# The preparation phase of the cross attention, moved into the projection phase

**Profiler page.** How to read it: one execution, slowest core, us unless ns; L and a number is a source line. 1 busy time by engine, 2 the same in 40 slices (tenths; PEclk the granted TensorE clock), 3 DMA queues, 4 the chain that set the end, 5 groups by cost and what they waited for, 6 DMA issues and landing times. The chain is left out here.

```text
span 1703.3 us, 32952 instructions
## 1 busy us (share of the span) xinstructions
PE 1583.2 (93%) x13085; PEld 1114.7 (65%) x13085; DVE 1048.2 (62%) x2378; ACT 823.9 (48%) x1378; POOL 682.3 (40%) x613
## 2 busy tenths in 40 slices
PE   6955999999999999999999999999999479799997
PEld 3623777777777777777777777777777355544543
DVE  5543566565666656566665666666565457746886
ACT  7532545555555555555554555555444413344332
POOL 3121445353454535444453545445354417100222
PEclk9976999999999999999999999999999789897999
DMA  6875778787878879789887888978876300201110
GB/s 184 221 277 131 147 156 166 153 186 137 171 157 150 169 158 184 140 161 165 152 162 158 179 143 158 171 146 181 143 143 114 90 13 2 76 1 35 40 38 25
DMA packets 569114, 229.22 MB, mean 135 GB/s; under 512 B 516307, under 2 KB 555423, under 8 KB 566913
## 3 DMA queue, kind: packets, MB, share of 16 engines
q1 hardware_dynamic: 568961, 227.12, 64.7%
HBM read 68.63 MB, written 32.58 MB: 59 GB/s over the span
## 5 line engine op out<-in xcount | busy, mean ns | idle before, releaser
L813 POOL TENSOR_TENSOR prob_l<-prob,prob_h 128x768 f16<-128x768 f32 (+1 forms) x256 | 409.0, 1618 | 644.4 <-ACT prob_h L1040 644.4
L52 PE MATMUL U_bank<-ctx_h,probT_h 128*128 128x256 f16 (+1 forms) x1536 | 419.0, 273 | 0.2 <-DMA probT_l<-prob_l 0.2
L54 PE MATMUL U_bank<-ctx_h,probT_l 128*128 128x256 f16 (+1 forms) x1536 | 418.5, 272 | 0.0
L53 PE MATMUL U_bank<-ctx_l,probT_h 128*128 128x256 f16 (+1 forms) x1536 | 418.4, 272 | 0.0
L1109 DVE TENSOR_REDUCE maxes<-S 128x1 f32<-128x512 f32 (+1 forms) x384 | 261.6, 681 | 207.4 <-PE S L54 206.9
L1032 ACT ACTIVATE prob<-S,negmax 128x1508 f32<-128x1508 f32 x128 | 193.9, 1515 | 309.8 <-DVE negmax L1114 309.8
L52 PE MATMUL S<-ctxT_h,q_fold_h 128*128 128x512 f16 (+2 forms) x1024 | 323.0, 325 | 14.1 <-DMA ctxT_l<-ctx_l 8.4
L53 PE MATMUL S<-ctxT_l,q_fold_h 128*128 128x512 f16 (+2 forms) x1024 | 332.3, 325 | 0.0
L54 PE MATMUL S<-ctxT_h,q_fold_l 128*128 128x512 f16 (+2 forms) x1024 | 313.4, 325 | 0.0
L1040 ACT ACTIVATE prob_h<-prob 128x768 f16<-128x768 f32 (+1 forms) x256 | 198.4, 829 | 0.3
L54 PEld LDWEIGHTS U_bank<-ctx_h,probT_l 128*128 128x128 f16 (+1 forms) x1536 | 150.1, 98 | 17.7
(11 more groups left out here) (357 smaller groups left out, 3085.8 us busy)
## 6 DMA issues: line engine op xcount, KB each, us to landing
ctx_nat<-in_ctx SPq DMA_DIRECT2D x16, 1408.0 KB
skew_score_scratch<-rel_ext SPq DMA_DIRECT2D x32, 280.0 KB, 3.6
expert_f<-in_w SPq DMA_DIRECT2D x24, 256.0 KB, 3.3
kt_scratch<-KT SPq DMA_DIRECT2D x4, 1488.0 KB, 12.9
KT_b<-kt_scratch SPq DMA_DIRECT2D x16, 372.0 KB, 3.3
v_scratch<-v_out SPq DMA_DIRECT2D x11, 512.0 KB, 5.0
V_b<-v_scratch SPq DMA_DIRECT2D x16, 308.0 KB
rel_q<-skew_score_scratch SPq DMA_DIRECT2D x64, 77.0 KB, 2.6
```

What stands on the lines that cost most here:

```text
L52: pe.matmul(out, lh, rh, start=first, stop=False)
L53: pe.matmul(out, lh, rl, start=False, stop=False)
L54: return pe.matmul(out, ll, rh, start=False, stop=last)
L813: pool.tensor_tensor(lo[:, c], prob[:, c], hi[:, c], ALU.subtract).then_inc(psplit_lo, 1)
```

**Starting point.**

| what | value |
|---|---|
| median of 3 runs | 1703.7 us (1702.91 to 1707.85) |
| the profiled execution's own time | 1705.01 us |
| its span | 1703.3 us |
| PE busy | 1583.2 us, 93% of the span |
| DVE, ACT, POOL busy | 62%, 48%, 40% |

**Task.**

```python
q = heads(layernorm(x) @ Wq)                       # 16 heads of 64
ctx_t, ctx_i, ctx_a = ctx[:, :77], ctx[:, 77:93], ctx[:, 93:]     # ctx is 16 x 1601 x 256
text  = attention(q, ctx_t @ Wk, ctx_t @ Wv)       # with relative positions rel_k, rel_v
image = attention(q, ctx_i @ Wk_ip, ctx_i @ Wv_ip) * (tanh(alpha) + 1)
audio = attention(q, ctx_a @ Wk_ap, ctx_a @ Wv_ap) * (tanh(beta) + 1)
x = x + (text + image + audio) @ Wo + bo
```

**Change tried.** The phase `prepare` is gone. Its work, and the first part of `cross_attention`, stand in `project`:

- The loads of `Wk_ap`, `Wv_ap`, the first context, the relative rows and the gains are issued among the loads of the other weights. The query rows are loaded right after the store of the queries, for which SyncE now waits, before the stores of the keys.
- Behind each of value chunks 0 to 5 one sixth of the first context is split and turned; behind chunks 6 to 9 the audio key weights are turned and split and the query diagonals filled; behind chunk 10 `Wv_ap` is split (its low part by GpSimd) and the relative values. The 8 first folds follow the last chunk, in 3 banks in place of 5.
- Memory is shared to make room: the stored queries lie over the split and turned context and the folds (`Front`), `Wq` and `Wk` over the audio weights, the value chunks' buffers over `Wk_ip` and the turned x, the text and image context over `ctx_nat`.
- `OT` is zeroed by GpSimd at the start of `cross_attention`.

```diff
@@ project, SyncE
+            if n == 4:
+                sp.wait_ge(job_lo, Q)
+                context.load_first(sp)
...
         for s in range(2):
             sp.dma_start(scr["q"][s].rearrange("b p f -> p b f"), qT[s][:, :, :, :].rearrange("p b m q -> p b (m q)")).then_inc(q_stored, 16)
+        sp.wait_ge(q_stored, 32)
+        for b in range(2):
+            queries.load(sp, b)
...
             sp.dma_start(scr["v"][row:row + n, :], v_out[c % VB][0:n, :, :].rearrange("p s n -> p (s n)")).then_inc(v_stored[c % VB], 16)
             row += n
+            if c == 0:
+                sp.wait_ge(front.pad_zeroed, 2)
+            if c < NPREP:
+                sp.wait_ge(front.csplit_lo, c + 1)
+                for s in range(2):
+                    sp.dma_start_transpose(front.ctxT[s][:, 2 * c:2 * c + 2, :, :].rearrange("d c k j -> d (c k) j"),
+                                           front.ctx_s[s][:, 2 * c:2 * c + 2, :].rearrange("j c d -> j (c d)")).then_inc(front.ctxt_loaded[c // 2], 16)
@@ project, ScalarE, behind the jobs of chunk c
+            g = c - NPREP
+            if c == 0:
+                act.wait_ge(context.loaded, 32)
+                act.wait_ge(q_stored, 32)
+                act.wait_ge(front.pad_zeroed, 2)
+            if c < NPREP:
+                for ps, cs in ctx_chunks(c):
+                    ins = split_hi(act, front.ctx_s[0][ps, cs, :], context.nat[ps, cs, :], SA)
+                ins.then_inc(front.csplit_hi, 1)
+            elif g in range(PAIRS // 2):
+                act.wait_ge(wk_turned, g + 1)
+                src, dst = wk_job(g)
+                split_hi(act, dst[0], src, SW).then_inc(wk_hi, 1)
+            elif g == PAIRS // 2:
+                act.wait_ge(w_loaded["Wv_ap"], 16)
+                split_hi_in_place(act, audio.wv[0][:, :, :], staged[0][:, :, :], SW, (w_scaled, 6)).then_inc(w_hi, 1)
...
+        for p in range(PAIRS):
+            act.wait_ge(front.fold_ready, p + 1)
+            split_hi(act, front.qf[0][:, :, p, :], by_k(bank[:, FOLD_BANKS[p % 3], :]), SA / (SA * SW)).then_inc(front.fold_hi, 1)
@@ project, TensorE, behind the last chunk
+        pe.wait_ge(queries.ready, 4)
+        pe.wait_ge(wk_lo, PAIRS // 2)
+        for p in range(PAIRS):
+            if p >= len(FOLD_BANKS):
+                pe.wait_ge(front.fold_lo, p + 1 - len(FOLD_BANKS))
+            for k in range(KD):
+                mm = mm3(pe, bank[:, FOLD_BANKS[p % 3], k * P:(k + 1) * P], [w[:, p, k * P:(k + 1) * P] for w in audio.wkT],
+                         [q[:, p, :] for q in queries.tiles[0]])
+            mm.then_inc(front.fold_ready, 1)
@@ perceiver_layer
-            phase(project, a, scr, x, ident)
-            OT = keep.sb("OT", [P, PAIRS, T])
...
-                phase(prepare, a, scr, OT, audio, rel, queries, context.load_first, ident)
-                phase(cross_attention, scr, OT, audio, rel, queries, context, ident)
+                rel, queries, front = RelativeTables(s), QueryDiagonals(s, scr["q"]), Front(s)
+                phase(project, a, scr, x, ident, audio, rel, queries, context, front)
+                OT = keep.sb("OT", [P, PAIRS, T])
+                phase(cross_attention, scr, OT, audio, rel, queries, context, front, ident)
```

More of the change, by code:

```diff
@@ new lines, with __init__, zero, load @@
+class RelativeTables:
+    def __init__(self, m):
+        self.kT = [m.sb(f"relkT_{n}", [P, NREL], F16) for n in "hl"]
+        self.far = m.sb("far", [P, 2, TXT])
+class QueryDiagonals:
+    def __init__(self, m, q):
+        self.tiles = [[m.sb(f"q_diag_{n}{i}", [P, PAIRS, P], F16) for n in "hl"] for i in range(2)]
+        self.rows = m.sb("q_rows", [P, 2, 2, PAIRS, NQ], F16)
+        self.q = q
+        self.zeroed = m.sem("q_diag_zeroed")
+        self.loaded = m.sem("q_rows_loaded")
+        self.ready = m.sem("q_diag_ready")
+    def zero(self, pool):
+        for parity in range(2):
+            for s in range(2):
+                pool.memset(self.tiles[parity][s][:, :, :], 0.0).then_inc(self.zeroed, 1)
+    def load(self, sp, b):
+        for s in range(2):
+            sp.dma_start(self.rows[:, b % 2, s, :, :].rearrange("p m q -> p (m q)"), self.q[s, b]).then_inc(self.loaded, 16)
+    def block(self, b, s, e):
+        h = slice(e * HD, (e + 1) * HD)
+        return self.tiles[b % 2][s][h, :, h], self.rows[h, b % 2, s, :, :]
@@ new lines, with __init__ @@
+class Front:
+    def __init__(self, m):
+        C, F = NCH * D, KD * PAIRS * P
+        whole = m.sb("front", [P, 2 * B * PAIRS * NQ], F16)
+        self.qT = [whole[:, s * B * PAIRS * NQ:(s + 1) * B * PAIRS * NQ].rearrange("p (b m q) -> p b m q", b=B, m=PAIRS) for s in range(2)]
+        self.ctx_s = [whole[:, s * C:(s + 1) * C].rearrange("p (c d) -> p c d", c=NCH) for s in range(2)]
+        self.ctxT = [whole[:, (2 + s) * C:(3 + s) * C].rearrange("p (c k j) -> p c k j", c=NCH, k=KD) for s in range(2)]
+        self.qf = [whole[:, 4 * C + s * F:4 * C + (s + 1) * F].rearrange("p (k m q) -> p k m q", k=KD, m=PAIRS) for s in range(2)]
+        self.pad_zeroed = m.sem("ctx_pad_zeroed")
+        self.fold_ready, self.fold_hi, self.fold_lo = m.sem("fold_ready"), m.sem("fold_hi"), m.sem("fold_lo")
+        self.ctxt_loaded = [m.sem(f"ctxT_loaded{n}") for n in range(SB)]
+        self.csplit_hi, self.csplit_lo = m.sem("csplit_hi"), m.sem("csplit_lo")
@@ L144, in project, with by_k, ctx_chunks @@
+def by_k(bank):
+    return bank[:, 0:KD * P].rearrange("p (k q) -> p k q", k=KD)
+def ctx_chunks(j):
+    if 2 * j + 2 < NCH:
+        return [(slice(0, P), slice(2 * j, 2 * j + 2))]
+    return [(slice(0, P), slice(2 * j, 2 * j + 1)), (slice(0, TAIL), slice(2 * j + 1, 2 * j + 2))]
+def project(nc, m, a, scr, x, ident, audio, rel, queries, context, front):
+    qT = front.qT
     xn = m.sb("xn_a", [P, TT, D])
     xnT = [m.sb(f"xnT_a{s}", [P, KD, T], F16) for s in "hl"]
-    ctx_ti = m.sb("ctx_ti", [TI, B, D])
+    ctx_ti = context.nat[0:TI, :, :]
@@ L150, in project @@
     names = ["Wq", "Wk", "Wk_ip", "Wv", "Wv_ip"]
-    W = {n: [m.sb(f"{n}_{s}", [P, KD, INNER], F16) for s in "hl"] for n in names}
+    W = {n: [m.sb(f"{n}_{s}", [P, KD, INNER], F16) for s in "hl"] for n in names[2:]}
+    W["Wq"] = [w[:, :, :].rearrange("p m d -> p (m d)").rearrange("p (k n) -> p k n", k=KD) for w in audio.wkT]
+    W["Wk"] = audio.wv
+    loads = names + ["Wk_ap", "Wv_ap"]
     VB = 4
     KT = m.sb("KT", [P, B, 2, PAIRS, TI], F16)
-    v_out = [m.sb(f"v_out{i}", [P, 2, INNER], F16) for i in range(VB)]
+    v_out = W["Wk_ip"] + [t[:, :, :] for t in xnT]
+    k_rows = m.sb("relk_rows", [NREL, 2, HD])
+    v_rows = m.sb("relv_rows", [NREL, HD])
+    v_heads = m.sb("relv_heads", [NREL, 2, INNER], F16)
+    far_e = [m.sb(f"far{e}", [P, 2, TXT]) for e in range(2)]
+    zeros = m.sb("zeros", [P, 4 * PAD])
     bank = m.ps("bank_a", [P, 8, 512])
@@ L160, in project @@
     ctx_loaded = m.sem("ctx_ti_loaded")
-    w_loaded = {n: m.sem(f"{n}_loaded") for n in names}
+    w_loaded = {n: m.sem(f"{n}_loaded") for n in loads}
     w_hi = m.sem("w_hi")
@@ L184, in _ @@
         sp.dma_start(x[:, :, :], a["x"].rearrange("(t b) q d -> (b q) t d", b=2)).then_inc(x_loaded, 16)
-        for n, name in enumerate(names):
+        for n, name in enumerate(loads):
             if n >= 2:
@@ L191, in _ @@
                     sp.dma_start(ctx_ti[rows, :, :], a["ctx"][:, rows, :].rearrange("b j d -> j b d")).then_inc(ctx_loaded, 16)
+            if n == 1:
+                for c in range(2):
+                    sp.dma_start(k_rows[:, c, :], a["rel_k"]).then_inc(k_loaded, 16)
+                sp.dma_start(v_rows[:, :], a["rel_v"]).then_inc(v_loaded, 16)
+                for c, ab in enumerate(("alpha", "beta")):
+                    sp.dma_start(audio.gains[:, c:c + 1], a[ab].rearrange("(a b) -> a b", a=1).broadcast_to([P, 1])).then_inc(ab_loaded, 16)
+                sp.wait_ge(zeros_made, 1)
+                for slot in range(4):
+                    sp.dma_start(scr["skew_p"][slot], zeros[:, :]).then_inc(pads_stored, 16)
+            if n == 4:
+                sp.wait_ge(job_lo, Q)
+                context.load_first(sp)
         sp.wait_ge(job_hi, K)
@@ L211, in _ @@
         sp.wait_ge(kt_stored, 64)
-        sp.wait_ge(q_stored, 32)
+        sp.wait_ge(relv_stored, 16)
+        sp.wait_ge(pads_stored, 64)
     @block.gpsimd
@@ L222, in _, with wk_job @@
             pool.tensor_tensor(W[names[n]][1][:, :, :], staged[n % 2][:, :, :], W[names[n]][0][:, :, :], ALU.subtract).then_inc(w_lo, 1)
+        pool.wait_ge(q_stored, 32)
+        for s in range(2):
+            pool.memset(front.ctx_s[s][96:P, NCH - 1, :], 0.0).then_inc(front.pad_zeroed, 1)
+        pool.wait_ge(front.pad_zeroed, 2)
+        for e in range(2):
+            pool.memset(far_e[e][:, :, :], 1.0).then_inc(far_ready, 1)
+        for e in range(2):
+            pool.wait_ge(far_ready, 2)
+            below, above = far_e[e][:, 0, :], far_e[e][:, 1, :]
```

(85 more changed lines are left out.)

208 lines of the change are left out of this document (60 added, 148 removed).

**Forecast.** TensorE, at full clock, was taken to bound the untouched rounds from 180 us to the end of the cross attention. An exponential 25 us earlier plus 1 to 2 us gave 1703.7 - 26.5, about 1677 us, range 1667 to 1691.

**After the run.** Run time went down by 0.9%.

| | before | after |
|---|---|---|
| median | 1703.7 us | 1688.45 us (1688.41 to 1691.41, 3 runs) |
| ratio of the times, after to before | | 0.991, 95% interval 0.988 to 0.9939 |
| span of the profiled execution | 1703.3 us | 1686.7 us |
| last conversion of a value part ends (VectorE) | 108.0 us | 129.0 us |
| first exponential starts | 154.76 us | 139.36 us |

The kernel is 15.25 us faster, where 26.7 were forecast. The first exponential comes 15.4 us earlier. From the end of the values to that exponential there are now 10.3 us in place of 46.7, so 36.4 us have left that gap; but the values end 21.0 us later, and 36.4 - 21.0 = 15.4. Another 2.0 us are won up to the third exponential.

A forecast was written before the change was run, and what follows sets the result against it.

The forecast's parts named there:

- the preparation leaves the path and is not given back in the rounds: Between values' end (107.3 us) and first exponential (154.76): all leaves the path if it fits; front savings reach the end in full.
- the second round, at full clock earlier, gives 1 to 2 us more: After the first exponential: the second round runs at full clock earlier and adds 1 to 2 us of gain.
- a share of context or weights fits behind each chunk: Value stretch: 2.6 us a chunk, conversions take ScalarE about 1.2, so one sixth of the context or one weight turn fits.
- I add 4 us for DMA: Value stretch: full DMA engines, later key stores and queued value stores free value buffers later; 4 us, phase end about 122.
- 11 us from the old end of the values to the end of the phase: After chunk 10: Wv_ap passes and relative values about 5 us, then chunk 11 and eight folds; phase closes near 118.
- 8 us from the end of the phase to the first exponential: After the phase: first scores at partly halved clock with their maxima, about 8 us; exponential about 130, 25 us earlier.
- The sum: Whole kernel: phase end about 122 us, first exponential about 130, total 1703.7 - 26.5, about 1677 us.
- The way to a slower kernel: Value stretch grows from 31 to over 80 us as transposes and stores slow each other; about 1712 us; slower 0.04.

**Why the prediction was right on the direction and put the gain 11 us too high.**

The main cause of the measured gain of 15.25 us: the context's twelve transposes and the rest of the preparation left the path to the first exponential, which starts at 139.36 us in place of 154.76. With the transposes alone put back bare behind the last value store, the first exponential starts at 154.39 and the kernel takes 1706.9 us, against 1706.2 for the kernel before on that chip. The main cause of what is missing: the values are converted in 12 chunks through four buffers, and chunk 4, the first to use a buffer again, waited 12.5 us in place of 6.3 for it, since its store came late behind query and key stores that SyncE issued 10 to 12.6 us later than before. With the loads of the query rows and of Wv_ap moved behind the fourth value store that wait was 4.6 us.

- **That the preparation leaves the path and is not given back in the rounds: right.** The third exponential is 17.4 us earlier, the last of the 128 also 17.4, the span 16.6.
- **That the second round, at full clock earlier, gives 1 to 2 us more: right.** From the first to the third exponential it takes 13.7 us in place of 15.7.
- **That a share of context or weights fits behind each chunk: right for ScalarE.** Its share takes 0.62 us and VectorE's 0.68; with the transposes taken out from between the value stores the values ran 0.5 us faster at most. What the prediction left out is TensorE's own work there: with the weight turns a chunk takes 3.0 us in place of 2.6 (with the transposes out of the way, the stores of chunks 8, 9 and 10 went out at 113.88, 116.90 and 119.94, and TensorE was busy throughout from 110 to 120 us).
- **"I add 4 us for DMA": the mechanism right, the term mis-sized, and this is the step that failed.** It was to hold the late buffers. Chunk 4 started 9.8 us later than before (90.81 to 100.57); 3.0 of these came from the front, 6.8 from the stores. The prediction named SyncE's wait for the query stores, but not the load of Wv_ap ahead of them, whose wait for its staging memory held the query stores themselves by 10 us. From chunk 4 to chunk 10 it took 17.2 us in place of 12.1, another 5.1: before, TensorE had run ahead during the short stall and the chunks caught up; now the stall was long, the granted clock 0.73 from 100 to 110 us, and the chunks carried more work. How these three share the 5.1 us no run parts. Together 11.9 us against the 4 allowed.
- **A value stretch that starts later than before: not in the sum, and it cost 3.0 us in the profiled run.** The first value conversion starts at 77.85 in place of 74.86. TensorE began to turn the text and image context 1.05 us later and took 4.29 us in place of 2.78, at a granted clock of 0.63 in place of 1.00. In seven traces of changed kernels these turns took 2.78 to 5.22 us, once at full clock; with the added small loads put one weight later they took 5.22. What decides it stays open.
- **11 us from the old end of the values to the end of the phase: right to 1 us, partly by luck.** From the first conversion of chunk 10 to the end of the phase it took 16.1 us (117.74 to 133.81), where the forecast comes to 15.1 (102.90, its start before, to 118). The low part of the relative values took 4.30 us in place of 1.22; three folds that could be converted in one go won part of it back.
- **8 us from the end of the phase to the first exponential, at a partly halved clock: 5.6 us here, and that is luck.** The granted clock was 1.00 in this stretch. In the one other trace with that clock it took 5.6 us too; in four traces in which the phase ended earlier the clock was 0.69 to 0.73 there, and it took 7.3 to 7.7 us.
- **The sum.** Forecast end of the phase 122 us, measured 133.8: 3.0 + (11.9 - 4) + 1.0 = 11.9 us. From there to the first exponential 2.5 us fewer than forecast, so it came 9.4 us late of the forecast 130. Of the other 2 us, 1.3 are that the profiled execution of the kernel before was that much above its median, the rest lies behind the rounds.
- **The way to a slower kernel, transposes and stores choking each other: refuted.** With the transposes moved behind all stores the wait ahead of chunk 4 was 12.7 us against 12.5. The price given for that way doesn't follow from its terms either: a value stretch 49 us longer, less the 30.5 us that the sum saves without its allowance for DMA, is about 1722 us and not 1712.

When both loads were moved behind the fourth value store, the relative values split earlier and the small loads put later, the kernel took 1682.1 us against 1707.4 for the kernel before on that chip, a gain of 25.2 us, near the forecast. The trace shows part of this: the first exponential starts 5.7 us earlier than in the kernel after. The other 4 us or so of the larger gain lie behind it or between the chips, and stay open. With the two loads moved and nothing else the first exponential came 3.8 us earlier, but the ratio to the kernel before (0.9873, interval 0.9857 to 0.989) still touches that of the change (0.991, 0.988 to 0.9939). In the run with all the moves 4.4 and 8.5 us of waiting for buffers remain, ahead of chunks 4 and 8. The second is mostly SyncE's own queue again: chunk 4 was converted at 94.9 us, its store was issued at 104.6, behind transposes and the moved loads, and landed 6.5 us later. How much of the waits would stay with fewer bytes to move no run shows, as none moved fewer.

**What to carry to other kernels.**

Hiding a phase behind another also adds its waits to every in-order engine of the host phase, the one that issues DMA above all. For each load that is moved forward, look at what its wait holds up behind it in the same program, and place it behind the stores that set buffers free. Where the DMA engines are already full, price the stretch by the first buffer that must come back, not by the busy time of the computing engines. Add up the issuing engine's own time as well: here SyncE issued without a pause for 30 us (79.6 to 110 us with both loads moved), and a finished chunk waited 8 us for its store to be issued.

**What the runs showed of the hardware that was not expected.**

- Beside a GpSimd subtraction that reads two operands in SBUF, a VectorE operation with two SBUF operands stood until GpSimd had ended and took 4.30 us in place of 1.22. The Trainium skill, SBUF — State Buffer, section "Who interferes with whom", states that a VectorE instruction with two SBUF inputs contends with a GpSimd instruction that reads SBUF, and that the shared ports are an exclusive lock; the trace agrees, GpSimd having started 0.83 us before VectorE, and VectorE ending 1.07 us after GpSimd. The same page of the Trainium skill says that a GpSimd instruction that only writes doesn't block it. In the kernel before, GpSimd's 6.92 us fill of `OT` ran beside the same VectorE operation, and it took 1.22 us:

```profile
114.78 1.22 DVE L64 SCALAR_TENSOR_TENSOR relv_heads<-relv_rows,relv_heads 33x1024 f16<-33x1024 f32 x1 [0.74 <-ACT relv_heads L59]
```

```profile
114.83 6.92 POOL L530 MEMSET OT<- 128x8192 f32 x1
```

- In the kernel after each pair of DMA transposes held SyncE for 2.7 to 3.5 us, about what two of them take back to back (16.04 us for twelve). Between its value stores they cost the values 0.5 us at most, since TensorE's 3.0 us a chunk was as long; with the first stall shortened they helped to open a second one.
- The issue of one plain DMA held SyncE for 5.3 to 8.0 us when the key stores stood in the queue ahead of it, against 0.3 to 0.6 us for most others. SyncE's program then stands still for everything behind it.
- The same 24 matmuls of the first scores were busy for 3.99 us at a granted clock of 1.00 and for 5.7 to 6.2 us at 0.69 to 0.73, that is partly at 1.2 GHz in place of 2.4. The four runs with the lower clock are those whose phase ended 4 to 7.4 us earlier, and each of them lost 1.7 us or more of that again ahead of the first exponential.
